# An expert layer behind windowed attention on 8 cores: one gather per expert matrix, and half of w1 kept as bf16 in DRAM

## The chip, the cores and the metric
The kernel runs on all 8 cores of one Trainium2 chip. Each core computes 1024 of the 8192 tokens with its own copy of all weights; the cores exchange nothing. The metric is the device time in microseconds of the slowest core.

## What is computed
One layer: windowed causal attention with 16 heads and a latent for keys and values, a layer norm, a routed feed-forward part with 32 experts (8 per token) beside a shared one, and a second layer norm. Cut to what matters here:

```python
mask = (ki <= qi) & ((qi - ki < 128) | (ki < 16))
out = softmax(where(mask, q @ k.T * scale, min)) @ v      # per head, 128 wide
x = layernorm(x + out @ Wo)
scores = sigmoid(x @ gate_w.T)        # choose 2 of 4 groups, then 8 of 32 experts
x_lat = x @ fc1_w.T                                       # 2048 -> 1024
h = relu(einsum('tl,eil->eti', x_lat, w1)) ** 2 * cw      # w1, w2: 32 x 1024 x 1024
y_lat = einsum('eti,eli->tl', h, w2)
x = layernorm(x + y_lat @ fc2_w.T + relu(x @ up.T) ** 2 @ down.T)
```

## The kernel before
Each engine has its own instruction list, written out by hand; semaphores tie them together. GpSimd issues every transfer that casts, gathers, scatters or adds, in one queue and in order; SyncE issues the plain ones. The weights lie in DRAM as f32 and are cast to bf16 by the transfer that loads them.

*Attention.* GpSimd loads x (x0b) and Wkv, then runs a loop over the heads. Head h waits until the q projection of head h-2 is done, then issues Wq, Wk and Wv of head h and one transfer of zeros into a slice of `xs`, the table in which each expert's tokens will be gathered (162 blocks of 128 rows, bf16, 1024 wide). TensorE projects head h+1 (k, then v, then q) between the score, transpose and value matmuls of head h. After the last head come three transfers of 4 MiB of zeros (the `yl` buffers, to which expert results are added), one for `meta`, and the first two tiles of Wo. The later ones wait for the Wo matmuls that free their buffer, and bring fc1 with them.

*Between.* Layer norm, gate, fc1, and on VectorE the routing. It ranks the experts by their token count; `widx` holds, for each rank, the rows of w1 and w2 to gather. An expert matrix is 1024 x 1024 in f32. Before, it is 512 rows of 2048, and four gathers of 128 rows fill `w1s` or `w2s` (2 MiB in bf16), with two buffers of each.

*Shared FFN.* Four quarters (`S4`), each of 8 up tiles (L507 on TensorE, 32 matmuls) and 16 down tiles (L520, 16 matmuls), weights in two buffers each (`ups`, `dns`). In quarters 1 and 2 GpSimd also scatters the tokens to `xs` (`send`), in quarter 3 it gathers w1 and w2 of the expert slots q = 0 and 1, one gather after each load of up and after each second load of down.

*Experts.* The slots q = 0 to 31 take the ranks from both ends (`ORDER`: 0, 31, 1, 30, ...), in units of up to four blocks; 47 units and 162 blocks in all. A unit is 64 matmuls with w1 (L552), the transposes of the next unit's tokens (L533), and 16 matmuls per block with w2 (L569). TensorE waits for s_w1 and s_w2 at the first unit of a slot. On GpSimd the unit loop issues half of w2 of slot q+1 before the first unit of slot q and the other half after its first two blocks, and w1 of slot q+2, into the buffer that slot q leaves, in pieces between the blocks of its last unit. `add_y` waits for the block's eviction and adds it into `yl` by an indirect transfer; it waits for the addition three blocks earlier. The loads of fc2 (fc2a, fc2b) go out in slots 30 and 31:

```python
for b in range(n):
    if u == LAST[q] and q + 2 < NE:
        for j in range(4 * b // n, 4 * (b + 1) // n):
            load_w1(q + 2, j)
    add_y(u, b)
    if w == 0 and 0 < q < NE - 1 and b < 2:
        load_w2(q + 1, 2 + b)
```

## Time and profile before

| | us |
|---|---|
| median of the 2 runs | 3117.4 |
| the runs | 2974.56, 3260.25 |
| span of the profiled execution (core 0, the slowest) | 2937.7 |
| spans of the 8 cores | 2898.1 to 2937.7 |
| attention, to the first Wo matmul | 561.13 |
| experts, TensorE from its first to its last w1 or w2 matmul | about 1484 to 2745 |

The profile is of one execution; its own time is not listed beside its span. The runs are timed without the profiler and from end to end, and the lower of them, 2974.56, is 36.9 us above the span. Lines (L552) are those of the kernel before. "DMA share" is the mean busy share of the core's 16 DMA engines and can exceed 1 a little, since packets overlap; "GB/s" is what they wrote, so that a load that casts f32 to bf16 has read twice that. PEclk is TensorE's granted clock as a share of 2.4 GHz. Times in windows count from the span's start.

### The profile page before, as it was taken

The page shows a single profiled execution, that of the slowest core. Times are in us where ns is not written, and L with a number is a line of the kernel's source. Part 1 is how long each engine was busy: PE and PEld are TensorE (multiplying, and loading weights), DVE is VectorE, ACT ScalarE, POOL GpSimd, SP SyncE. Part 2 cuts the span into 40 slices and gives each one's busy share as a digit, 9 for nine tenths or more (in the row PEclk, how much of TensorE's full clock was granted, in tenths as well). Part 3 has the DMA queues.
Part 4 walks back from the last instruction along what each step waited for, and adds up shares of the span by engine and source line. Part 5 has one row for each costly group of instructions (what it writes and reads, how often), then busy time and mean ns, then how long its engine had stood idle before and what let it go on. Part 6 is the DMA issues. An engine that isn't in the chain of part 4 may idle for free.

```text
span 2937.7 us, 37430 instructions; the slowest of 8 cores (2898.1 to 2937.7 us)
## 1 busy us (share of the span) xinstructions
PE 2432.2 (83%) x13008; PEld 1203.4 (41%) x13008; DVE 921.0 (31%) x1484; ACT 735.3 (25%) x1380; POOL 841.1 (29%) x759
## 2 busy tenths in 40 slices
PE   0889889795699876878798999999999989999391
PEld 0444444342554332333344444444455545444130
DVE  0133333214423102020233333333334433333337
ACT  0344444202112010202022232232233323332011
POOL 1011011001200245441213434434344444443103
PEclk9887777798589998999999999999999999999695
DMA  9544445660004686768649888888899999999802
GB/s 213 145 135 119 139 130 170 147 114 14 15 1 65 84 101 99 111 102 119 115 91 157 160 155 162 162 162 157 165 169 163 170 182 177 182 182 169 229 0 115
DMA packets 161123, 385.17 MB, mean 131 GB/s; under 512 B 48000, under 2 KB 53264, under 8 KB 160304
## 3 DMA queue, kind: packets, MB, share of 16 engines
q0 software_dynamic: 109120, 309.77, 60.5%
q1 hardware_dynamic: 51824, 73.00, 8.1%
q8 instruction: 114, 1.87, 0.3%
q14 instruction: 65, 0.53, 0.1%
HBM read 472.63 MB, written 165.38 MB: 217 GB/s over the span
## 4 chain that ended last, share of the span: by engine, by line
PE 64%; DMA 14%; DVE 6%; issue 6%; ACT 5%; another core or an unknown queue 3%; POOL 1%; SPq 1%; DVEq 0%; ACTq 0%; POOLq 0%
PE pA L552 15%; PE pB L569 9%; PE pC L569 9%; PE pA L507 6%; PE pA L339 5%; DMA ups<-up 4%; DMA dns<-dn 4%; DMA w2s<-w,widx 3%; PE pB L520 3%; PE pA L414 3%; PE pA L480 2%; ACT xT L738 2%; PE pB L466 2%; PE pT L533 2%
## 5 line engine op out<-in xcount | busy, mean ns | idle before, releaser
L552 PE MATMUL pA<-xT,w1s 128*128 128x512 bf16 (+23 forms) x3008 | 533.1, 336 | 9.9 <-ACT ub L749 7.6
L749 ACT ACTIVATE ub<-pA 128x512 f32<-128x512 f32 x376 | 224.1, 597 | 861.9 <-PE pA L552 840.8
L1176 POOL DMA_INDIRECT yl<-ysb,meta_i x162 | 266.8, 1647 | 568.2 <-DVE ysb L1012 404.3
L552 PEld LDWEIGHTS pA<-xT,w1s 128*128 128x128 bf16 x3008 | 278.3, 98 | 260.9 <-issue 17.4
L1003 DVE TENSOR_TENSOR hT<-ub 128x512 bf16<-128x512 f32 x376 | 259.1, 692 | 283.6 <-ACT ub L749 282.5
L569 PE MATMUL pB<-w2s,hT 128*128 128x512 bf16 x1296 | 297.0, 383 | 21.7 <-DMA w2s<-w,widx 20.6
L569 PE MATMUL pC<-w2s,hT 128*128 128x512 bf16 x1296 | 294.6, 381 | 6.6 <-DMA w2s<-w,widx 6.6
L507 PE MATMUL pA<-x1b,ups 128*128 128x512 bf16 x1024 | 242.6, 400 | 47.9 <-DMA ups<-up 47.9
L569 PEld LDWEIGHTS pB<-w2s,hT 128*128 128x128 bf16 x1296 | 126.3, 99 | 173.2 <-issue 28.2
L569 PEld LDWEIGHTS pC<-w2s,hT 128*128 128x128 bf16 x1296 | 126.1, 98 | 156.6 <-issue 9.4
L1012 DVE TENSOR_SCALAR ysb<-pB,meta_i 128x1024 f32<-128x1024 f32 x81 | 104.0, 1284 | 270.4 <-PE pB L569 270.4
L1108 POOL DMA_INDIRECT w1s<-w,widx x128 | 136.0, 1062 | 161.2 <-PE pA L552 106.4
L1012 DVE TENSOR_SCALAR ysb<-pC,meta_i 128x1024 f32<-128x1024 f32 x81 | 104.0, 1284 | 242.1 <-PE pC L569 242.1
L507 PEld LDWEIGHTS pA<-x1b,ups 128*128 128x128 bf16 x1024 | 103.2, 102 | 186.8 <-issue 81.2
L738 ACT ACTIVATE xT<-pT 128x1024 bf16<-128x1024 bf16 x162 | 155.0, 1023 | 79.9 <-PE pT L533 79.9
L520 PE MATMUL pB<-interb,dns 128*128 128x512 bf16 x512 | 128.2, 408 | 48.8 <-DMA dns<-dn 48.7
L993 DVE TENSOR_TENSOR acc<-acc,pB 128x1024 f32<-128x1024 f32 x32 | 39.1, 1221 | 404.7 <-PE pB L520 404.7
L1115 POOL DMA_INDIRECT w2s<-w,widx x128 | 137.4, 1074 | 39.1 <-issue 38.5
L724 ACT ACTIVATE ubuf<-pA 128x512 f32<-128x512 f32 x64 | 38.2, 597 | 439.7 <-PE pA L507 439.7
L339 PE MATMUL pA<-x0b,wqh 128*128 128x512 bf16 x512 | 139.9, 436 | 0.0
L520 PE MATMUL pC<-interb,dns 128*128 128x512 bf16 x512 | 119.0, 387 | 19.8 <-DMA dns<-dn 19.6
L1060 POOL DMA_DIRECT2D wqh<-wq x16 | 9.1, 571 | 436.0 <-PE pA L339 436.0
(183 smaller groups left out, 2515.2 us busy)
## 6 DMA issues: line engine op xcount, KB each, us to landing
xst<-xs SPq DMA_DIRECT2D x30, 1024.0 KB, 18.5
xs<-zero POOLq DMA_DIRECT2D x7, 2816.0 KB, 13.8
ups<-up POOLq DMA_DIRECT2D x32, 512.0 KB, 8.8
dns<-dn POOLq DMA_DIRECT2D x64, 256.0 KB, 4.8
yl<-zero POOLq DMA_DIRECT2D x3, 4096.0 KB, 43.2
yt<-yl SPq DMA_DIRECT2D x24, 512.0 KB, 16.6
xs<-zero POOLq DMA_DIRECT2D x5, 2304.0 KB, 12.4
xst<-xs SPq DMA_DIRECT2D x11, 768.0 KB, 8.6
```

The lines of the kernel that those rows point to most:

```text
L339: ins = t.matmul(pwin(b), wqh[sl][:, fc * 128:(fc + 1) * 128], x0b[:, fc * TH + 128 + w0:fc * TH + 640 + w0], start=(fc == 0), stop=(fc == ...
L507: ins = t.matmul(pwin(b), ups[sl][:, c * 128:(c + 1) * 128], x1b[:, c * 1024 + w0:c * 1024 + w0 + 512], start=(c == 0), stop=(c == DC - 1))
L520: ins = t.matmul(pwin(f"{b}.{wi}"), dns[sl][:, cl * 128:(cl + 1) * 128], interb[:, cl * 1024 + wi * 512:cl * 1024 + wi * 512 + 512], start ...
L552: ins = t.matmul(pwin(b)[:, 0:nc_u], w1s[sl][:, lc * 1024 + mi * 128:lc * 1024 + (mi + 1) * 128], xT[u % 2][:, lc * 512:lc * 512 + nc_u], ...
L569: ins = t.matmul(pwin(f"{pb}.{wi}"), hT[u % 2][:, ic * 512 + b * 128:ic * 512 + b * 128 + 128], w2s[sl][:, ic * 1024 + wi * 512:ic * 1024 ...
L738: s.activation(xT[u % 2][:, :].rearrange("p (l k) -> p l k", l=MC) [:, :, b * 128:(b + 1) * 128], PT[bt][:, :].rearrange("p (l k) -> p l k ...
L749: s.activation(ub[mi % 2][:, :], pwin(b), AF.Relu).then_inc(done[b], 1)
L1003: v.tensor_mul(hT[u % 2][:, mi * 512:mi * 512 + 512], ub[mi % 2][:, :], ub[mi % 2][:, :]).then_inc(s_ht, 1)
L1012: v.tensor_single_scalar(ysb[k % NYB][:, :], PS[pb][:, :], meta_f[:, 2 * k + 1:2 * k + 2], ALU.mult).then_inc(done[pb], 1)
L1108: g.indirect_dma_start(out=w1s[q % 2][:, j * 2048:(j + 1) * 2048], out_offset=None, in_=d_w1, in_offset=bass.IndirectOffsetOnAxis(ap=widx[ ...
L1115: g.indirect_dma_start(out=w2s[q % 2][:, j * 2048:(j + 1) * 2048], out_offset=None, in_=d_w2, in_offset=bass.IndirectOffsetOnAxis(ap=widx[ ...
L1176: g.indirect_dma_start(out=d_yl[k % NYL], out_offset=bass.IndirectOffsetOnAxis(ap=meta_i[:, 2 * k:2 * k + 1], axis=0), in_=ysb[k % NYB][:, ...
```

## The change
Each expert matrix is now 128 rows (w2: 8192 numbers; w1: two tables of 4096, one per half). w2 of a slot is one gather. w1 is two: the second half is gathered from f32 as before, the first half from `w1b`, a bf16 table in DRAM that the kernel writes itself. Four transfers per head, put between the loads of Wv and the zeros, read `w1p` (f32) and write `w1b`, 64 in all; GpSimd waits for them on a new semaphore, s_cast, before the first gather. The order on GpSimd also changes: all of w2 of the next slot goes out before the first unit, and all of w1 before the last block of the last unit. The constants behind `widx` and the layout of the inputs follow.

```diff
-    d_w1 = nc.dram_tensor("w1", [NE * 512, 2048], F32, kind="ExternalInput").ap()
-    d_w2 = nc.dram_tensor("w2", [NE * 512, 2048], F32, kind="ExternalInput").ap()
+    d_w1p = nc.dram_tensor("w1p", [NE * 128, 4096], F32, kind="ExternalInput").ap()
+    d_w1 = nc.dram_tensor("w1", [NE * 128, 4096], F32, kind="ExternalInput").ap()
+    d_w1b = nc.dram_tensor("w1b", [NE * 128, 4096], BF16, kind="Internal").ap()
+    d_w2 = nc.dram_tensor("w2", [NE * 128, 8192], F32, kind="ExternalInput").ap()
...
-        step(v.tensor_scalar(perm, perm, 512.0, None, ALU.mult))
-        step(v.tensor_tensor(widx[:, :].rearrange("p (r j) -> p r j", j=4),
-                             perm.unsqueeze(2).to_broadcast([128, NE, 4]),
-                             pj.unsqueeze(1).to_broadcast([128, NE, 4]), ALU.add))
+        step(v.tensor_scalar(perm, perm, 128.0, None, ALU.mult))
+        step(v.tensor_tensor(widx[:, :], perm, pj.to_broadcast([128, NE]), ALU.add))
...
             g.dma_start(wvh[sl][:, :], d_wv[h]).then_inc(s_wv[sl], 16)
+            for e in (2 * h, 2 * h + 1):
+                for j in range(2):
+                    g.dma_start(d_w1b[e * 128:(e + 1) * 128, j * 2048:(j + 1) * 2048],
+                                d_w1p[e * 128:(e + 1) * 128, j * 2048:(j + 1) * 2048]
+                                ).then_inc(s_cast, 16)
...
-        def load_w1(q, j):
-            c = 4 * ORDER[q] + j
+        def load_w1(q):
+            c = ORDER[q]
             g.indirect_dma_start(
-                out=w1s[q % 2][:, j * 2048:(j + 1) * 2048], out_offset=None, in_=d_w1,
+                out=w1s[q % 2][:, 0:4096], out_offset=None, in_=d_w1b,
                 in_offset=bass.IndirectOffsetOnAxis(ap=widx[:, c:c + 1], axis=0),
                 bounds_check=last_w, oob_is_err=False).then_inc(s_w1[q % 2], 16)
-
-        def load_w2(q, j):
-            c = 4 * ORDER[q] + j
             g.indirect_dma_start(
-                out=w2s[q % 2][:, j * 2048:(j + 1) * 2048], out_offset=None, in_=d_w2,
+                out=w1s[q % 2][:, 4096:8192], out_offset=None, in_=d_w1,
+                in_offset=bass.IndirectOffsetOnAxis(ap=widx[:, c:c + 1], axis=0),
+                bounds_check=last_w, oob_is_err=False).then_inc(s_w1[q % 2], 16)
+
+        def load_w2(q):
+            c = ORDER[q]
+            g.indirect_dma_start(
+                out=w2s[q % 2][:, :], out_offset=None, in_=d_w2,
                 in_offset=bass.IndirectOffsetOnAxis(ap=widx[:, c:c + 1], axis=0),
                 bounds_check=last_w, oob_is_err=False).then_inc(s_w2[q % 2], 16)
...
                         g.wait_ge(s_xs, 16 * 128)
-                    if mi < 4:
-                        load_w1(0, mi)
-                    else:
-                        load_w2(0, mi - 4)
+                        g.wait_ge(s_cast, 16 * 64)
+                    if mi == 0:
+                        load_w1(0)
+                    if mi == 4:
+                        load_w2(0)
...
-                    if mo < 8:
-                        load_w1(1, mo // 2)
-                    else:
-                        load_w2(1, mo // 2 - 4)
+                    if mo == 1:
+                        load_w1(1)
+                    if mo == 9:
+                        load_w2(1)
...
-                load_w2(q + 1, 0)
-                load_w2(q + 1, 1)
+                load_w2(q + 1)
...
-                if u == LAST[q] and q + 2 < NE:
-                    for j in range(4 * b // n, 4 * (b + 1) // n):
-                        load_w1(q + 2, j)
+                if u == LAST[q] and q + 2 < NE and b == n - 1:
+                    load_w1(q + 2)
                 add_y(u, b)
-                if w == 0 and 0 < q < NE - 1 and b < 2:
-                    load_w2(q + 1, 2 + b)
```

GpSimd's list at heads 0 and 1, before:

```order
L1060 DMA wqh_77<-wq 128x2048
L1061 DMA wkh_73<-wk 128x512
L1062 DMA wvh_75<-wv 128x512
L1067 DMA xs<-zero 128x8x1024
L1060 DMA wqh_78<-wq 128x2048
L1061 DMA wkh_74<-wk 128x512
L1062 DMA wvh_76<-wv 128x512
L1067 DMA xs<-zero 128x10x1024
```

The same heads in the changed kernel (w1p is the f32 half, w1b the bf16 table):

```order
L1061 DMA wqh_77<-wq 128x2048
L1062 DMA wkh_73<-wk 128x512
L1063 DMA wvh_75<-wv 128x512
L1066 DMA w1b<-w1p 128x2048 x4
L1073 DMA xs<-zero 128x8x1024
L1061 DMA wqh_78<-wq 128x2048
L1062 DMA wkh_74<-wk 128x512
L1063 DMA wvh_76<-wv 128x512
L1066 DMA w1b<-w1p 128x2048 x4
L1073 DMA xs<-zero 128x10x1024
```

Four casts per head now stand between the weights of a head and its zeros, and so ahead of the next head's weights.

GpSimd's list in the last quarter of the shared FFN, up tiles, before (slot 0's buffers are w1s_116 and w2s_118):

```order
L1142 DMA ups_93<-up 128x2048
L1108 DMA w1s_116<-w,widx 128x2048
L1142 DMA ups_94<-up 128x2048
L1108 DMA w1s_116<-w,widx 128x2048
L1142 DMA ups_93<-up 128x2048
L1108 DMA w1s_116<-w,widx 128x2048
L1142 DMA ups_94<-up 128x2048
L1108 DMA w1s_116<-w,widx 128x2048
L1142 DMA ups_93<-up 128x2048
L1115 DMA w2s_118<-w,widx 128x2048
L1142 DMA ups_94<-up 128x2048
L1115 DMA w2s_118<-w,widx 128x2048
```

The same place in the changed kernel:

```order
L1152 DMA ups_93<-up 128x2048
L1114 DMA w1s_116<-w1b,widx 128x4096
L1118 DMA w1s_116<-w,widx 128x4096
L1152 DMA ups_94<-up 128x2048
L1152 DMA ups_93<-up 128x2048
L1152 DMA ups_94<-up 128x2048
L1152 DMA ups_93<-up 128x2048
L1125 DMA w2s_118<-w,widx 128x8192
L1152 DMA ups_94<-up 128x2048
L1152 DMA ups_93<-up 128x2048
```

The eight gathers between the loads of up have become three, in two places. Likewise for slot 1 between the loads of dn.

GpSimd's list where slots 0 and 1 end, before (slot 1, with buffers 117 and 119, has two blocks):

```order
L1108 DMA w1s_116<-w,widx 128x2048
L1176 DMA yl<-ysb_128,meta_i 1024x1024
L1108 DMA w1s_116<-w,widx 128x2048
L1176 DMA yl<-ysb_129,meta_i 1024x1024
L1115 DMA w2s_118<-w,widx 128x2048 x2
L1108 DMA w1s_117<-w,widx 128x2048 x2
L1176 DMA yl<-ysb_126,meta_i 1024x1024
L1115 DMA w2s_118<-w,widx 128x2048
L1108 DMA w1s_117<-w,widx 128x2048 x2
L1176 DMA yl<-ysb_127,meta_i 1024x1024
L1115 DMA w2s_118<-w,widx 128x2048
L1115 DMA w2s_119<-w,widx 128x2048 x2
```

The same place in the changed kernel:

```order
L1187 DMA yl<-ysb_128,meta_i 1024x1024
L1114 DMA w1s_116<-w1b,widx 128x4096
L1118 DMA w1s_116<-w,widx 128x4096
L1187 DMA yl<-ysb_129,meta_i 1024x1024
L1125 DMA w2s_118<-w,widx 128x8192
L1187 DMA yl<-ysb_126,meta_i 1024x1024
L1114 DMA w1s_117<-w1b,widx 128x4096
L1118 DMA w1s_117<-w,widx 128x4096
L1187 DMA yl<-ysb_127,meta_i 1024x1024
L1125 DMA w2s_119<-w,widx 128x8192
```

All of slot 2's w2 (w2s_118) now stands before the first addition of slot 1, where half of it stood behind; its w1 (w1s_116) went from four places into one, before the last block of slot 0.

## Rows read from the trace of the kernel before

**Rows 1.** page part 2, 40 slices of the span in tenths.

```profile
PE   0889889795699876878798999999999989999391
DMA  9544445660004686768649888888899999999802
```

**Rows 2.** windows: us, busy PE, PEld, DVE, ACT, POOL; PEclk, DMA share, GB/s.

```profile
0.00:98.00 98.00, 20.09 (x105) 9.79 (x106) 1.29 (x6) 4.25 (x7) 9.07 (x17) 1.00 1.00 222
127.00:480.00 353.00, 314.43 (x1910) 157.98 (x1909) 121.84 (x519) 163.02 (x504) 34.92 (x52) 0.77 0.46 128
...
187.70:195.50 7.80, 5.95 (x51) 3.44 (x49) 3.52 (x15) 4.97 (x16) 0.00 (x0) 0.78 1.05 374
500.00:536.00 36.00, 33.79 (x191) 16.49 (x190) 11.72 (x50) 14.42 (x45) 0.00 (x0) 0.77 1.03 310
2530.00:2700.00 170.00, 156.44 (x955) 80.53 (x954) 63.99 (x77) 53.76 (x78) 74.54 (x59) 0.98 1.03 178
```

**Rows 3.** DMA from 181 to 208 us, one head: packets, MB, share; one issue.

```profile
q0 software_dynamic: 1152, 3.67, 48.1%
...
xs<-zero POOLq DMA_DIRECT2D x1, 2816.0 KB, 13.4
```

**Rows 4.** GpSimd's waits, whole span: us in total, times, longest.

```profile
POOL wqh L1060 <- PE pA L339: 436.0, 14, 117.5
...
POOL yl L1176 <- DMA yl<-ysb,meta_i: 87.2, 14, 13.9
```

**Rows 5.** TensorE's waits from 1480 to 2765 us.

```profile
PE pT L533 <- ACT xT L738: 45.1, 69, 0.9
PE pB L569 <- DMA w2s<-w,widx: 20.6, 3, 9.8
...
PE pC L569 <- DMA w2s<-w,widx: 6.6, 2, 4.4
```

**Rows 6.** GpSimd's DMA queue from 561 to 706 us, Wo and fc1.

```profile
q0 software_dynamic: 2592, 11.54, 46.4%
```

**Rows 7.** GB/s in 40 slices from 500 to 536 us.

```profile
GB/s 309 341 337 341 346 341 373 332 373 355 355 346 341 328 328 360 341 332 355 355 355 355 350 350 332 314 337 296 246 237 223 196 209 146 196 237 241 205 332 355
```

**Rows 8.** Wo's tile woh (landing of its 16 loads), GpSimd's and TensorE's timeline.

```profile
DMA to landing us min/median/max: 5.0/6.3/59.0
...
488.76 1.62 POOL L1082 DMA_DIRECT2D woh<-wo  x2
...
561.13 15.43 PE L414 MATMUL pA<-ao,woh 128*128 128x512 bf16 x64 [0.73 <-ACT ao L660]
```

**Rows 9.** TensorE's waits from 1330 to 1484 us, the last quarter.

```profile
PE pB L520 <- DMA dns<-dn: 13.9, 7, 3.2
PE pA L507 <- DMA ups<-up: 12.2, 6, 4.0
PE pC L520 <- DMA dns<-dn: 4.5, 2, 3.3
```

**Rows 10.** TensorE's timeline at three waits for w2s: start us, us, what, idle before.

```profile
1588.89 4.89 PE L569 MATMUL pB<-w2s,hT 128*128 128x512 bf16 x16 [9.82 <-DMA w2s<-w,widx]
...
2400.10 5.30 PE L569 MATMUL pC<-w2s,hT 128*128 128x512 bf16 x16 [4.42 <-DMA w2s<-w,widx]
2405.23 3.62 PE L569 MATMUL pB<-w2s,hT 128*128 128x512 bf16 x16
...
2725.87 6.41 PE L569 MATMUL pB<-w2s,hT 128*128 128x512 bf16 x16 [9.17 <-DMA w2s<-w,widx]
```

**Rows 11.** windows without and with such a wait, columns as in rows 2.

```profile
1600.00:1607.00 7.00, 7.00 (x34) 3.14 (x32) 2.77 (x3) 0.60 (x1) 4.29 (x4) 1.00 1.02 163
2725.00:2733.00 8.00, 7.13 (x21) 2.71 (x22) 0.54 (x1) 0.00 (x0) 0.00 (x0) 0.59 1.11 200
```

**Rows 12.** GpSimd's timeline before the last wait.

```profile
2687.11 0.95 POOL L1194 DMA_DIRECT2D fc2a<-fc  x1 [5.06 <-PE pA L552]
...
2700.98 1.04 POOL L1115 DMA_INDIRECT w2s<-w,widx  x1 [0.30 <-issue]
```

More of the change, by code:

```diff
@@ L97, in build_nc @@
     slots = sb("slots", [128, 64], I32, 70688)
-    widx = sb("widx", [128, NE * 4], I32, 70944)
+    widx = sb("widx", [128, NE], I32, 70944)
     msrc_i = sb("msrc_i", [128, 128], I32, 71456)
@@ L227, in build_nc @@
     s_zero = sem("s_zero")
+    s_cast = sem("s_cast")
     s_xs = sem("s_xs")
@@ L544, in tensor_prog @@
             if w == 0:
-                t.wait_ge(s_w1[sl], 64 * gen)
+                t.wait_ge(s_w1[sl], 32 * gen)
             for b in range(n):
@@ L560, in tensor_prog @@
             if w == 0:
-                t.wait_ge(s_w2[sl], 64 * gen)
+                t.wait_ge(s_w2[sl], 16 * gen)
             for b in range(n):
@@ L785, in routing @@
         back, tri4 = cst[:, 64:96], cst[:, 96:112]
-        pj, tok = cst[:, 112:116], cst[:, 116:124]
+        pj, tok = cst[:, 112:113], cst[:, 116:124]
         read_out(v, ("gate",))
@@ L1099, in gpsimd_prog @@
         last_w = g.alloc_register("last_w")
-        g.reg_mov(last_w, NE * 512 - 1)
+        g.reg_mov(last_w, NE * 128 - 1)
         last_slot = g.alloc_register("last_slot")
@@ L1295, in _prep_weights @@
                 .transpose(0, 3, 2, 1).reshape(16, 128, 4096))
-    w["w1"] = f(i["L0_ffn_w1"].reshape(32, 1024, 8, 128).transpose(0, 3, 2, 1)
-                .reshape(16384, 2048))
+    w1 = (i["L0_ffn_w1"].reshape(32, 1024, 8, 128).transpose(0, 3, 2, 1)
+          .reshape(4096, 8192))
+    w["w1p"] = f(w1[:, 0:4096])
+    w["w1"] = f(w1[:, 4096:8192])
     w["w2"] = f(i["L0_ffn_w2"].reshape(32, 1024, 8, 128).transpose(0, 3, 2, 1)
-                .reshape(16384, 2048))
+                .reshape(4096, 8192))
     w["ident"] = np.eye(128, dtype=np.float32).astype(ml_dtypes.bfloat16)
@@ L1310, in _prep_weights @@
     cst[:, 96:112] = (g4[None, :] < g4[:, None]).reshape(16)
-    cst[:, 112:116] = k[:, None] * 4 + g4[None, :]
+    cst[:, 112] = k
     cst[:, 116:124] = np.arange(8)[None, :] * 128 + k[:, None]
```

## The prediction, made before the changed kernel was run
> **What bounds the kernel now.** I read the page's slices first, then windows by stage, then what TensorE waits for, then the DMA queues. In [rows 1] TensorE is busy for 83% of the span, and the slices of the DMA engines fall into two kinds: about half busy during attention (slices 2 to 7), nearly full in the expert stage (slices 21 to 38). So the change takes work from the full stretch and puts it, with more bytes than it saves, into the half-empty one. The prediction is a sum of three stretches: attention up to the first Wo matmul, the last quarter of the shared FFN, and the experts.
>
> Attention: between 127 and 480 us the DMA engines are busy 0.46 of the time [rows 2]. One head takes 27 us of TensorE and 13.0 us of the DMA engines (48.1% of 27 us, 3.67 MB written, [rows 3]). GpSimd only waits there (436 us for TensorE's q projections, [rows 4]), so issuing is free.
>
> Experts: of its idle time there TensorE spends 45.1 us on the xT evictions, which the change leaves alone, and 27.2 us (20.6 and 6.6, five waits) on w2 gathers [rows 5]. Whatever the DMA engines' share, that is nearly all a faster gather can return. From 2530 to 2700 us the engines are full (1.03), yet TensorE is busy 156.44 of 170 us [rows 2]: it is still the bound, with the DMA just behind.
>
> **Term 1, the 64 casts.** Each reads 1 MiB of f32 and writes 0.5 MiB of bf16, DRAM to DRAM: 0.524 MB written, 1.573 MB of DRAM traffic. The trace has no such transfer, so its price c is bounded from both sides.
> From below: the nearest rows are the casting loads of Wo and fc1, 11.54 MB written in 46.4% of 145 us, so 67.3 us, 5.83 us per MB [rows 6]; that makes c = 3.06 us.
> From above: add the write as a second step. Zero filling alone writes DRAM at 374 GB/s in one head's burst, so 1.40 us, together 4.46 us; and that rate falls to 310 when all the cores fill the yl buffers at once [rows 2], so the whole is stretched by 374/310, to c = 5.4 us.
> In between stands the memory itself. While all cores write zeros, the slices of that window mostly read 330 to 355 GB/s [rows 7], with the DMA engines never free. In the first 98 us, 222 GB/s arrive [rows 2]; 8.5 MB of those 21.8 MB come from f32 of twice the size, so the memory gives 309 GB/s. After the change each head has 1.57 MB of weights to read, 2.9 MB of zeros to write [rows 3] and 6.3 MB of cast traffic, 10.8 MB in 27.3 us, or 394 GB/s. No stretch of this trace sustains that. At 350 GB/s a cast costs 4.5 us.
> The Trainium skill (HBM Reference, Specifications) puts the share of one core, with both cores of a pair streaming, at about 358 GB/s; by that an estimate for c is 4.4 us, and the trace's 330 to 355 agrees.
>
> What the cover is: in today's trace the first Wo matmul starts at 561.13 us, and its weights were issued at 488.76 and landed 59.0 us later, at 547.8 [rows 8]. The DMA work before that landing is 98 us at the start (share 1.00), 0.46 x 353 = 162 us for 13 heads, 13 us for the last, and some 52 us for the yl zeros and the first Wo load: 325 us. So 236 us of engine time are idle, and the delay is 64 c - 236, not below nothing. c = 3.06 gives 196 us, all hidden: 0. c = 4.5 gives 288, a delay of 52. c = 5.4 gives 110. By bytes alone (30 MB at the start, 60 MB for heads 2 to 15, 12.8 MB of zeros and meta, 1 MB of Wo, 101 MB of casts, 204 MB at 350 GB/s) it is 584 us and a delay of 23. The loads of weights don't fill the memory, so something between applies; I go nearer to the 52, since the queue is served in order and can't pair a load with a cast: **+45 us**, which is c = (236 + 45)/64 = 4.4; ends 0 and +110.
> Where it shows: one queue serves everything that GpSimd issues in order, so the casts and zeros of head h-1 stand ahead of the weights of head h. Wk has one head (27 us) from issue to use, of which landing takes about 7. With 13.0 + 4 x 4.4 = 30.6 us of work per head against 27.3, the queue falls behind by 3.3 us a head, and from about head 7 TensorE waits at the k projection, some 25 us in all; the other 20 are a wait for the first Wo load, behind the yl zeros. The start is safe: heads 0 and 1 add 35 us of casts behind Wkv, which has landed by then. The added wait on s_cast comes at 1325 us, 700 us after the last cast: nothing.
>
> **Term 2, gathers into expert slots 0 and 1 beside the last quarter of up and dn.** Today 16 gathers of 0.5 MB stand one at a time between the weight loads; the waits there are 13.9, 12.2 and 4.5, together 30.6 us [rows 9]. The change puts them down in four heaps: w1 costs 6.1 us for the f32 half and about 3.1 for the bf16 half (1.05 MB at 310 to 374 GB/s), 9.2; w2 12.2. A load of up has the 32 matmuls of the tile before as cover, 7.1 us (twice sixteen, [rows 10]), and needs at least 5.0, as Wo's of the same size [rows 8], so the two heaps ahead of it cost about 7 and 10; one of dn has sixteen matmuls, 3.5 us, and is half the size, some 4 us, so 10 and 13. With the rest of the waits of dn (about 7, since six of eight gaps lose their gather) this is 47 us against 30.6. Fewer pauses mean fewer restarts at the low clock. I take **+10**, ends 0 and +17.
>
> **Term 3, the experts.** The late w2 gathers go out in one piece at the start of the unit before, no longer after that unit's first two blocks. The waits are 9.82, 4.42 and 9.17 us in the shown cases [rows 10]. Behind each, sixteen matmuls take 4.89, 5.30 and 6.41 us against 3.62: the granted clock, 1.00 in a stretch without such a pause, is 0.59 over the last one [rows 11], so the engine runs at 1.2 GHz, not 2.4, for a while after it has stood idle. That adds 1.27 + 1.68 + 2.79 = 5.7 us. The last case is clearest: w2's last quarter is issued at 2700.98, after fc2a at 2687.11 with 2 MiB [rows 12]; in the new order all of it precedes fc2a. The bf16 half also takes 6.1 - 3.1 = 3.0 us per expert from the DMA engines, 96 us of the full stretch. Against it: w1 for two experts on is now issued whole at the last block. At the tightest (an expert of two blocks in between) it has about 23 us, and 9.2 are needed; w2 behind it has about 37 and lands at 25. The yl additions stand behind a heap of up to 12.2 us; GpSimd waits 87.2 us for them today [rows 4] with four buffers, without holding TensorE. 27.2 + 5.7 = 33, less 2 for some new wait: **-31**. Ends: +10 if the heaps do hold the additions, -45 if the emptier queue also removes small pauses. The 160 gathers less save GpSimd about 1.06 us each, on an engine that waits: nothing.
>
> **Sum.** The span of the profiled execution is 2937.7 us; the lower of the two runs shown is 2974.56, which leaves 36.9 us around the span. 2974.6 + 45 + 10 - 31 = **2999 us**, 0.8% above. The median of the two runs, 3117.4, lies between 2974.56 and 3260.25 and is not what these rows describe. A measurement of this kernel can tell about 2% (60 us) from no change.
>
> **Rivals.**
> A, the casts hide. If c stays at 3.06 us, attention costs nothing. For it: 236 us idle, and zeros at 374 GB/s in a burst. Against it: 394 GB/s are needed on every core. Time 2974.6 + 0 + 5 - 31 = 2949, chance 0.26.
> B, the cast is slow. If reading and writing DRAM hold an engine one after the other under a full memory, c = 5.4, attention +110, and the time is 2974.6 + 110 + 10 - 31 = 3064, 3.0% slower. It decides from 64 c - 236 = 81, which is c = 4.95 us. For it: no row excludes it, and weights lie first in a queue that never empties. Against it: the casting loads of Wo and fc1 read 343 GB/s (2 MB in 5.83 us) while they write SBUF, without a second step. Chance 0.28.
> The Trainium skill (DMA: Bandwidth & Descriptors, Latency and other measured facts) has copies between HBM tensors at 207 to 214 GB/s per direction; for 1.049 MB that is an estimate of 5.1 us, +90 us of attention, which speaks for B.
> C, the heaps win over the saving: the experts return nothing and attention costs 45: 3030, chance 0.07.
> D, the DMA stretch was holding TensorE more than its waits say, while the casts hide: 2974.6 - 60 or more, 2915 or less. TensorE's idle list speaks against it; chance 0.04.
> The forecast has 0.35. Its own range is 2975 to 3025.
>
> **The numbers.** The range is from just below A, 2940, to just above B, 3072. Faster by over 2% is D, 0.04. Slower by over 2% is B and a little of C, 0.30. The rest, 0.66, is within 2%.
>
> **What would show it.** Right: the DMA share in attention near 1.0 and the heads stretched from 27.3 to about 30 us from head 7 on, TensorE waiting for wkh and for the first woh, about 45 us in all; the expert stage shorter by about 31 us with no wait for w2s; its DMA share below 0.95. A is right if heads stay at 27.3 us. B is right if the late heads take some 34 us or the first Wo matmul starts after 641 us. Wrong in kind: waits for w1s in the experts, a wait of GpSimd on s_cast, or up and dn waiting for over 50 us in the last quarter.

## The result, and the profile after

The changed kernel took 3018.5 and 3022.92 us, median 3020.71, against the forecast of 2999. Its ratio to the kernel before is 1.0188, interval 1.0112 to 1.0264; further runs on another chip (r1_after below) gave 1.0222, 1.0178 to 1.0266. The ratio is not the quotient of the two medians, because the median of before holds one disturbed execution (3260.25); against 2974.56 alone it would be 1.0155. So the change costs about 2% (1.9 and 2.2% by the two ratios), where 0.8% was forecast. The time lies inside the stated range. But the prediction took its 0.8% for less than a measurement can tell from no change, and the interval of the ratio lies wholly above 1.

Where the time went, as medians over the eight cores of each trace, in us (stage borders are first matmuls on TensorE; "tail" is from the last w2 matmul to the first fc2 matmul; r0_before is a second profile of the kernel before):

| | before | after | r0_before | r1_after |
|---|---|---|---|---|
| attention, first Wkv matmul to first Wo matmul | 482.4 | 565.3 | 482.4 | 576.7 |
| shared FFN, first up to first w1 matmul | 599.6 | 617.0 | 616.9 | 628.7 |
| its last quarter alone | 155.3 | 171.4 | 154.9 | 171.5 |
| experts, first w1 to last w2 matmul | 1253.5 | 1224.7 | 1262.6 | 1224.1 |
| tail | 49.7 | 52.4 | 49.6 | 53.2 |
| span | 2925.6 | 3003.1 | 2954.3 | 3022.7 |

Attention lost 83 to 94 us, its forecast was 45; the last quarter lost 16 to 17, forecast 10; the experts returned 29 to 38, forecast 31. Only the first is far off.

The page's slices of the changed kernel (slowest core, core 1), to be held against [rows 1]:

```profile
PE   0977877779569988876779999999999999999481
DMA  9999999976000467677643888877777899999902
GB/s 209 160 169 169 170 172 166 197 206 108 7 14 8 67 85 114 111 107 104 112 77 92 161 170 170 168 154 161 157 152 163 171 184 189 204 185 181 238 0 112
```

In the first eight slices the DMA engines now read 9 everywhere, and TensorE fell from 8s and 9s mostly to 7s. Three slices, now 11 to 13, are empty, as three were before. The same in numbers, windows of the changed kernel (columns as in [rows 2]):

```profile
127.00:480.00 353.00, 274.46 (x1580) 134.96 (x1579) 102.22 (x434) 136.36 (x421) 51.33 (x86) 0.72 1.01 171
...
2530.00:2700.00 170.00, 159.25 (x988) 82.71 (x987) 68.91 (x82) 54.22 (x80) 57.81 (x42) 1.00 0.94 195
```

Attention: DMA share 1.01 where it was 0.46, TensorE 40 us less busy in the same 353. Each head writes the 3.67 MB of [rows 3] and 2.10 MB of casts; 5.77 MB at 171 GB/s is 33.7 us per head on average, against 27.3 before and the 30 of the forecast. Experts: share 0.94, the forecast said under 0.95, and the granted clock is 1.00.

What TensorE waited for from 100 to 660 us in the changed kernel (line, what it waited for, us in total, times, longest):

```profile
PE pA L317 <- DMA wkh<-wk: 66.9, 12, 14.4
...
PE pA L417 <- DMA woh<-wo: 6.3, 1, 6.3
```

TensorE's timeline at five k projections and the first Wo matmul (start us, us, what, idle before it and its releaser):

```profile
153.49 1.90 PE L317 MATMUL pA<-kvb,wkh 128*128 128x512 bf16 x8
...
195.31 3.57 PE L317 MATMUL pA<-kvb,wkh 128*128 128x512 bf16 x8 [14.44 <-DMA wkh<-wk]
...
236.35 3.57 PE L317 MATMUL pA<-kvb,wkh 128*128 128x512 bf16 x8 [11.35 <-DMA wkh<-wk]
...
307.92 3.57 PE L317 MATMUL pA<-kvb,wkh 128*128 128x512 bf16 x8 [4.35 <-DMA wkh<-wk]
...
337.55 1.90 PE L317 MATMUL pA<-kvb,wkh 128*128 128x512 bf16 x8
...
650.59 9.63 PE L417 MATMUL pA<-ao,woh 128*128 128x512 bf16 x35 [6.33 <-DMA woh<-wo]
```

The wait is the one foretold, a k projection waiting for Wk, and it comes early: at 195 us, which is the projection of head 3 (heads are counted from 0), not of head 7. Twelve such waits make 66.9 us. On this core, core 1, the first Wo matmul moved from 556.60 in the trace of before to 650.59, by 94 us, and 66.9 + 6.3 = 73 of them are these waits. For the rest, eight matmuls take 3.57 us behind a wait and 1.90 without one, and the granted clock from 127 to 480 us is 0.72 where it was 0.77 [rows 2]. Over all cores TensorE's busy time in attention, for the same work, grew from 425 to 446 us (medians).

Why it begins at head 3 shows in the stretch before it. The same window of core 1 (columns as in [rows 2]), before:

```profile
100.00:127.00 27.00, 23.41 (x156) 12.05 (x154) 1.35 (x4) 9.12 (x24) 2.70 (x4) 1.00 0.09 16
```

and in the changed kernel:

```profile
100.00:127.00 27.00, 23.85 (x162) 12.55 (x160) 0.00 (x0) 8.08 (x21) 1.13 (x3) 1.00 1.04 152
```

Before, the queue had done the first two heads' transfers by then (DMA share 0.09); now the casts and zeros of heads 0 and 1 are still under way (1.04). The last zeros of head 1 land at 148.4 us, where they landed at 101.6. So the queue enters the loop 47 us late, and Wk of head 3, issued at 153.19, lands 41.78 us later, as the first of these lines of the chain says (start, issue to landing):

```profile
153.19 41.78 DMA wkh<-wk
...
265.91 41.77 DMA wkh<-wk
...
364.73 32.35 DMA wkh<-wk
...
556.40 37.12 DMA wkh<-wk
```

The forecast had landing at about 7 us of 27 before; in these lines 32 to 42 us go by, with the casts and zeros of the head before ahead of it in the queue. From one k projection to the next it is 41.8 us at heads 2 to 3 and 41.0 at the next, but 27.8 to 34.9 from 308 us on: the heads are not stretched evenly. TensorE's waits in the last quarter, 1415 to 1590 us, to be held against [rows 9]:

```profile
PE pB L523 <- DMA dns<-dn: 28.7, 7, 11.3
PE pA L510 <- DMA ups<-up: 16.6, 4, 8.0
...
PE pC L523 <- DMA dns<-dn: 0.9, 1, 0.9
```

Together 46.2 us; the prediction had worked out 47 against 30.6. The longest waits grew from 4.0 us (up) and 3.3 (dn) to 8.0 and 11.3: fewer gathers, larger heaps. And in the experts, 1560 to 2830 us, against [rows 5]:

```profile
PE pT L536 <- ACT xT L741: 44.8, 68, 1.1
PE pB L523 <- DMA dns<-dn: 12.5, 3, 9.9
PE pA L555 <- ACT ub L752: 11.8, 22, 1.6
```

No wait for w2s is left; the dns row belongs to the end of the shared FFN.

### The profile page after: what moved, and what is told of

Same layout as the page of the kernel before. It is cut to its first block, busy times and chain, and to the rows that moved or that the text cites. A ratio compares the mean times of both kernels' runs of the same rounds, so it can differ in the third digit from the quotient of the medians.

```text
span 3021.3 us, 37335 instructions; the slowest of 8 cores (2979.1 to 3021.3 us)
## 1 busy us (share of the span) xinstructions
PE 2451.3 (81%) x13008; PEld 1207.2 (40%) x13008; DVE 919.9 (30%) x1484; ACT 736.4 (24%) x1380; POOL 698.2 (23%) x663
## 4 chain that ended last, share of the span: by engine, by line
PE 62%; DMA 19%; issue 5%; DVE 5%; ACT 4%; another core or an unknown queue 3%; SPq 1%; POOL 1%; DVEq 0%; ACTq 0%; POOLq 0%
PE pA L555 17%; PE pB L572 9%; PE pC L572 9%; DMA wkh<-wk 8%; DMA dns<-dn 5%; PE pA L510 5%; DMA ups<-up 3%; PE pB L523 3%; PE pA L342 3%; PE pA L417 3%; PE pA L483 2%; ACT xT L741 2%; PE pB L469 2%; PE pT L536 2%
## 5 line engine op out<-in xcount | busy, mean ns | idle before, releaser
L1187 POOL DMA_INDIRECT yl<-ysb,meta_i x162 | 258.0, 1592 | 856.0 <-DVE ysb L1013 597.1
L523 PE MATMUL pB<-interb,dns 128*128 128x512 bf16 x512 | 137.3, 429 | 71.5 <-DMA dns<-dn 71.5
L741 ACT ACTIVATE xT<-pT 128x1024 bf16<-128x1024 bf16 x162 | 154.9, 1023 | 90.5 <-PE pT L536 90.1
L910 DVE COPY pTe<-pT 128x256 bf16<-128x256 bf16 x128 | 37.3, 292 | 337.5 <-ACT pTe L658 337.5
L523 PE MATMUL pC<-interb,dns 128*128 128x512 bf16 x512 | 121.2, 392 | 20.9 <-DMA dns<-dn 20.7
L536 PE MATMUL pT<-ident,xst 128*128 128x128 bf16 x1296 | 92.5, 220 | 46.1 <-ACT xT L741 44.8
L417 PE MATMUL pA<-ao,woh 128*128 128x512 bf16 x512 | 113.5, 383 | 11.8 <-DMA woh<-wo 11.8
```

The lines of the kernel that those rows point to most:

```text
L417: ins = t.matmul(pwin(b), woh[sl][:, c * 128:(c + 1) * 128], ao[:, c * 1024 + w0:c * 1024 + w0 + 512], start=(c == 0), stop=(c == DC - 1))
L523: ins = t.matmul(pwin(f"{b}.{wi}"), dns[sl][:, cl * 128:(cl + 1) * 128], interb[:, cl * 1024 + wi * 512:cl * 1024 + wi * 512 + 512], start ...
L536: ins = t.transpose(PT[bt][:, lc * 128:(lc + 1) * 128], xst[u % 2][:, b * 1024 + lc * 128: b * 1024 + lc * 128 + 128], ident[:, :])
L741: s.activation(xT[u % 2][:, :].rearrange("p (l k) -> p l k", l=MC) [:, :, b * 128:(b + 1) * 128], PT[bt][:, :].rearrange("p (l k) -> p l k ...
L1187: g.indirect_dma_start(out=d_yl[k % NYL], out_offset=bass.IndirectOffsetOnAxis(ap=meta_i[:, 2 * k:2 * k + 1], axis=0), in_=ysb[k % NYB][:, ...
```

## The experiments

The theory to be tested was that the 64 casts are the whole loss of attention, by a price of about 5.2 us each; the rivals, that the new order on GpSimd or the long gathers cost it. Behind that stood two theories of the price: M, the DRAM that two cores share is full, and E, a transfer from DRAM to DRAM holds its engine for the read and then for the write. The runs come from several chips: r1_after, e1_order, e2_casts and m1 from one, r0_before, m2, e3_place and e4_split from a second, m3_alone and e5_three from a third. Ratios are against the kernel before on the same chip; stages are compared across chips where they have to be.

**The changed kernel again (r1_after).** No edit.

> The changed kernel again, as the yardstick for its parts on this chip. Theory M (the DRAM of a pair of cores is full while they cast) and theory E (a transfer from DRAM to DRAM holds a DMA engine longer than one into SBUF, neighbour or not) both expect it 1 to 3% slower than before, attention up by 75 to 93 us, w2s never waited for.

Median 3055.18 us, ratio 1.0222 (1.0178 to 1.0266). Attention 576.7, experts 1224.1. The loss repeats, on another chip.

**The order and the long gathers without the casts (e1_order).**

```diff
-            for e in (2 * h, 2 * h + 1):
-                for j in range(2):
-                    g.dma_start(d_w1b[...], d_w1p[...]).then_inc(s_cast, 16)
...
-                out=w1s[q % 2][:, 0:4096], out_offset=None, in_=d_w1b,
...
-                out=w1s[q % 2][:, 4096:8192], out_offset=None, in_=d_w1,
+                out=w1s[q % 2][:, :], out_offset=None, in_=d_w1,
```

> The change without its casts: w1 is one f32 table of 128 rows of 8192 per expert, one gather per matrix, issued where the changed kernel issues it. If attention's loss comes from the casts alone, the first Wo matmul starts at 561 us plus or minus 3. If the experts' gain comes from the order of the gathers, TensorE has under 5 us of waits for w2s and the stretch is 20 to 33 us shorter; if it comes from the bf16 half, under 10 us of it is left. The last quarter of up and dn costs about 10 us more than before. Time: order theory 0.985 to 0.997 of before; bf16 theory 1.000 to 1.010.

Ratio 1.0061 (1.0024 to 1.0098). Attention is back at 482.3 us: the casts are all of its loss. The last quarter is 176.5, 22 us over before, where 10 were expected. The experts took 1247.0, 15.6 less than r0_before and 23 more than with the bf16 half. Neither theory of the experts holds whole: the waits for w2s are gone, as the order theory has it, but the stretch is 16 us shorter and not 20 to 33, and the time lies where the bf16 theory put it. (Against e2_casts below, on the same chip and with the gathers as before, it is 22 us shorter.) Why 23 more than with the bf16 half shows in TensorE's waits of e1_order (core 1, 1510 to 2770 us):

```profile
PE pT L533 <- ACT xT L738: 45.3, 70, 0.9
PE pA L552 <- ACT ub L749: 29.8, 21, 7.7
...
PE pA L552 <- DMA w1s<-w,widx: 1.3, 1, 1.3
```

The same view of r1_after (core 0, 1602 to 2829 us):

```profile
PE pT L536 <- ACT xT L741: 44.0, 67, 0.9
PE pA L555 <- ACT ub L752: 7.6, 16, 1.0
```

A wait for `ub` of up to 7.7 us is no eviction's own time (0.6 us). ScalarE fills `ub` and VectorE empties it, and VectorE also writes `ysb`, which an addition must have read before. VectorE's waits for additions in the same windows, e1_order (core 1):

```profile
DVE ysb L1010 <- DMA yl<-ysb,meta_i: 119.8, 23, 9.8
```

and r1_after (core 0):

```profile
DVE ysb L1013 <- DMA yl<-ysb,meta_i: 14.2, 3, 6.3
```

In the trace of before there is no such wait in the experts. Of the 29.8 us of `ub` above, 28.0 stand beside or within 3 us behind one of them. On core 4 of the same run, where the wait for `ub` reached 6.1, a w2 matmul waited 3.6 us for `ysb` itself. Over all cores (medians) the waits for `ub` are 20.9 us against 7.6, those for `ysb` 4.0 against none, and TensorE's busy time, at a granted clock of 0.990 against 0.996, is 5.7 us longer: that makes up the 23. So the late additions are seen. That they are late because they stand behind a heap of f32 in GpSimd's queue is argued from the order of that queue; no run moved the heap alone. The tail is longer too: 60.2 us here against 49.6.

**The casts without the rest (e2_casts).** Before, with the 64 casts in the same place; nothing reads their result, w1 is gathered from f32 as before.

```diff
             g.dma_start(wvh[sl][:, :], d_wv[h]).then_inc(s_wv[sl], 16)
+            for e in (2 * h, 2 * h + 1):
+                for j in range(2):
+                    g.dma_start(d_w1b[...], d_w1p[...]).then_inc(s_cast, 16)
```

> The kernel before plus the 64 casts, whose result nothing reads; the gathers stay as before. Both theories: the first Wo matmul starts 75 to 93 us later, the rest of the program as before, time 1.025 to 1.032 of before. If part of attention's loss came from something else in the change, it is below 60 us here.

Ratio 1.0267 (1.0172 to 1.0363). Attention 573.7 us, +91; the shared FFN 616.6 and the experts 1268.9, as before. TensorE's wait for Wk has the same size as in the changed kernel (58.8 us and 54.6 at the median of the cores), here on core 4:

```profile
PE pA L317 <- DMA wkh<-wk: 65.3, 10, 10.6
```

The parts do not simply add up: 0.6% for e1_order and 2.7% here are more than the 2.2% of r1_after. What is in neither is the bf16 half, which needs the casts and the gathers together; against e1_order, r1_after returns 23 us in the experts, 12 in the shared FFN and 7 in the tail.

**The transfers by themselves (m1).** A kernel of its own: no attention and no experts, only groups of one kind of transfer, each waited for, on all 8 cores at once.

```python
# groups: 16 casting loads; 16 casts DRAM to DRAM; 32 f32 copies; 32 stores;
# 16 gathers with rows of 8 KB; 4 with rows of 32 KB; 16 of bf16;
# the gathers of 8 KB with every row out of bounds on odd cores; casts and stores in turn
for i in range(16):
    g.dma_start(d_b[i * 128:(i + 1) * 128, :], d_a[i * 128:(i + 1) * 128, :]
                ).then_inc(sems[1], 16)
g.wait_ge(sems[1], 16 * 16)
```

> Transfers alone, each group waited for before the next, all 8 cores at once; nothing of the reference is computed. Groups: 16 casting loads of 1 MiB f32 into SBUF; 16 casts DRAM to DRAM; 32 f32 copies of 0.5 MiB DRAM to DRAM; 32 stores of 0.5 MiB; gathers of f32 rows of 8 KB (16), of 32 KB (4), of bf16 rows of 8 KB (16); the gathers of 8 KB again, with every row out of bounds on the odd cores, so that the even ones have no neighbour; casts and stores in turn. Theory M: a cast takes 1.57 MB at 340 GB/s, 4.6 us, a copy 3.1 us, a store 1.5 us, a cast with its store 6.2 us. Theory E: a cast takes 5.1 us or more, a copy 2.5 us at 207 GB/s each way, a cast with its store 6.5 us or more. A casting load takes 3.1 us by both; without a neighbour 2.6 by M and 3.1 by E. One gather of 32 KB rows costs within 5% of four of 8 KB rows, 12.2 us; 1 MiB of bf16 rows 2.6 to 3.1 us.

Windows of m1, core 0, in that order without the last but one (the columns: us, VectorE, GpSimd, PEclk, DMA share, GB/s written):

```profile
5.00:57.00 52.00, 0.00 (x0) 7.14 (x14) 1.00 1.04 160
62.00:136.00 74.00, 0.00 (x0) 4.41 (x10) 1.00 0.98 106
142.00:241.00 99.00, 0.00 (x0) 12.26 (x25) 1.00 0.94 163
247.00:291.00 44.00, 0.00 (x0) 12.79 (x25) 1.00 1.01 355
297.00:345.00 48.00, 0.00 (x0) 12.80 (x13) 1.00 1.02 167
352.00:398.00 46.00, 0.00 (x0) 0.11 (x1) 1.00 1.01 171
405.00:452.00 47.00, 0.00 (x0) 11.91 (x12) 1.00 0.98 332
510.00:600.00 90.00, 0.00 (x0) 14.05 (x27) 1.00 0.96 176
```

And where its groups begin, timeline of GpSimd:

```profile
3.49 8.65 POOL L45 DMA_DIRECT2D buf<-a  x16 [2.79 <-DMA idxs<-idx]
58.63 7.78 POOL L50 DMA_DIRECT2D b<-a  x16 [46.49 <-DMA buf<-a]
137.96 16.30 POOL L55 DMA_DIRECT2D f<-a  x32 [71.54 <-DMA b<-a]
```

Sixteen casts take 79.3 us from issue to the next group, 4.96 us each, and a casting load into SBUF of the same f32 megabyte 55.1/16 = 3.45. By DRAM traffic (a cast reads twice what it writes) the groups are at 320, 318, 326, 355, 334, 342 and 332 GB/s: within 12% of each other, with pure stores at the top. Rows of 32 KB gain 171 against 167 on this core and 0 to 4% over the eight, so the length of rows is worth little here. A cast with a store behind it moves 352 (176 written, as much again read), so the two overlap a little: 95.6/16 = 5.98 us a pair, against 4.96 + 1.56. The copy (3.28 us) and the pair lie nearer to M's 3.1 and 6.2 than to E's 2.5 and 6.5; the cast lies between M's 4.6 and E's 5.1. The group left out above, gathers on the even cores alone, decided nothing: the odd cores were through with their part after 21 us and went on to the casts, and the even ones took 3.29 us a gather where M expected 2.6 and E 3.1.

**M or E, first try (m2).** The m1 groups with pauses of VectorE work between them, and with the odd cores ahead by half a period, so that each even core would run its group while its neighbour stood still.

```diff
+            for i in range(80):
+                v.tensor_copy(zg[:, :], zf[:, :]).then_inc(s_c, 1)
+                v.wait_ge(s_c, 80 * k + i + 1)
```

> Transfers alone, once more, but the odd cores run about 100 us ahead and pauses stand between the groups, so that in each group a core has the DRAM to itself while its neighbour pauses; nothing of the reference is computed. Groups: 16 casts DRAM to DRAM; 16 casting loads; 24 f32 copies; 32 stores; 16 gathers of bf16 rows. With the neighbour at work they took 4.9, 3.3, 3.2, 1.5 and 3.3 us each. Theory M (the memory of the pair is full): a cast falls to 3.3 us or less, a copy to 2.6 or less, a casting load to 2.7. Theory E (a transfer between DRAM and DRAM holds the engine): a cast stays at 4.4 us or more, a copy at 2.5 us or more, while load and store fall or stay.

It told nothing of a core alone: the odd cores were ahead by 134 us, and a group with its pause took about 126, so each group met the neighbour's next one. What it has instead is casts beside a neighbour that loads: 3.84 us a cast (61.5/16), less than the 4.96 beside a neighbour that casts.

**M or E, again (m3_alone).** Pauses of 110 copies, and a shorter lead, so that each group falls into the neighbour's pause. It leaves out all computation, as m1 does.

> The groups of the run before, but with the lead and the pauses set so that a core's groups fall into its neighbour's pauses (there the neighbour's next group overlapped them, so it told nothing of a core alone). Nothing of the reference is computed. Theory M: a cast alone takes 3.3 us or less, an f32 copy 2.6 or less, a casting load 2.7, a store 1.3. Theory E: a cast stays at 4.4 us or more and a copy at 2.5 or more.

Windows of m3_alone, core 0: casts, casting loads, f32 copies, stores, bf16 gathers (columns as for m1):

```profile
223.00:265.00 42.00, 0.00 (x0) 7.84 (x16) 1.00 0.95 200
353.00:395.00 42.00, 0.00 (x0) 8.47 (x16) 1.00 1.01 200
484.00:525.00 41.00, 0.00 (x0) 11.74 (x24) 1.00 0.94 307
614.00:658.00 44.00, 0.00 (x0) 16.76 (x32) 1.00 0.98 379
748.00:790.00 42.00, 0.00 (x0) 15.67 (x16) 1.00 0.97 397
```

With the neighbour still, the casts write 200 GB/s over the window where they wrote 106, and the copies 307 where they wrote 163: a cast takes 2.6 us, about half its price, and no more than a casting load, which writes the same 200. If the write were a second step on the engine (E), a cast would be dearer than a load here. It is not, so E falls. One core alone moves 600 GB/s of DRAM traffic with casts and 614 with copies, two together 2 x 318 and 2 x 326, hardly more. So the two cores of a pair share something that these kinds fill. Stores and bf16 gathers, which move each byte through DRAM once, gain less from an idle neighbour: 379 for 355 and 397 for 332. All this is as M has it. That what they share is the memory itself, and no path to it, isn't shown; and it has no single limit, since two cores together reach 2 x 355 with stores and 2 x 352 with casts and stores in turn.

**The casts where the queue has room (e3_place).** Two casts per head, the other 32 behind the last load of Wo, where the DMA engines stood idle.

```diff
-            for e in (2 * h, 2 * h + 1):
-                for j in range(2):
-                    g.dma_start(d_w1b[...], d_w1p[...]).then_inc(s_cast, 16)
+            for i in range(2 * h, 2 * h + 2):
+                cast_w1(i)
...
+        for i in range(2 * NH, 64):
+            cast_w1(i)
         produced(g, ("wo", DC - 1, 1))
```

> The changed kernel with two casts per head instead of four, the other 32 issued behind the last Wo load, where the DMA engines stood idle until the first up tile. By the price found (a cast is 4.9 to 5.1 us of the queue, 236 us of it are free in attention) 32 casts cost 163 us and hide: the first Wo matmul at 561 to 566 us. The other 32 take 160 us of the 200 from there to the first up tile: nothing there. Time 0.985 to 0.995 of before. If instead the delay grows with any cast (each one holds the weights behind it), attention is still 30 us or more longer and the time is 1.000 or more.

Ratio 0.9909 (0.9867 to 0.995): faster than before by 0.9%, and so faster than the change by about 3%. The DMA slices of its page:

```profile
DMA  9888888769924685867546888888888899999802
```

One window of attention on core 4, its slowest (columns as in [rows 2]):

```profile
127.00:480.00 353.00, 309.28 (x1885) 158.06 (x1910) 121.77 (x519) 163.07 (x504) 48.86 (x78) 0.77 0.85 167
```

Slices 11 to 13, empty in the changed kernel, now read 9, 2 and 4, and attention has a share of 0.85: 13.0 + 2 x 5.2 = 23.4 of 27.3 us is 0.86. The first Wo matmul comes 482.5 us after the first of Wkv, as before.

**The first slots in pieces (e4_split).** This is e3_place, with slots 0 and 1 gathered in seven pieces each between the loads of up and dn, by 13 more small steps on VectorE for their row numbers.

```diff
-                    if mi == 0:
-                        load_w1(0)
-                    if mi == 4:
-                        load_w2(0)
+                    if mi == 0:
+                        part_w1b(0)
+                    elif mi < 3:
+                        part_w1(0, mi - 1)
+                    elif mi >= 4:
+                        part_w2(0, mi - 4)
```

> The same, and slots 0 and 1 are gathered in seven pieces each between the loads of up and dn instead of three; 13 small VectorE steps are added for their indices. If the heaps of the changed order cost the last quarter, up and dn together are 10 to 25 us shorter than in the variant before it and the time is 0.978 to 0.988 of before. If its cost came from something else, there is no difference beyond 5 us.

Ratio 0.9894 (0.986 to 0.9928), no different from e3_place, so the expected 0.978 to 0.988 was missed. Its last quarter took 157.6 us, 11 less than e3_place's 168.8 and 3 over before: the heaps are most of what term 2 costs. In the sum it doesn't show: the whole shared FFN took 631.7 us against 627.0, and from core to core it differs by 40 us and more in either run.

**How the delay grows (e5_three).** This is e3_place with 48 casts in attention, 3 per head, and 16 behind Wo.

> The changed kernel with three casts per head in attention and 16 behind the last Wo load. If the delay is the queue's overflow, 64 c - 236 with c = 5.16 from the run with four per head (94 us), 48 casts give 12 us: the first Wo matmul at 565 to 580. If each cast delays by itself (1.47 us each, 94/64), it is at 630.

One execution, 3001.75 us beside 2953.48 for before. Attention 499.1, so 16.7 us late. What TensorE of core 1 waited for in attention (90 to 600 us):

```profile
PE pA L317 <- DMA wkh<-wk: 13.1, 4, 5.3
```

The same view of core 1 from 1480 us on:

```profile
PE pA L555 <- ACT ub L752: 50.9, 38, 4.2
```

The first bears out the overflow of term 1: 32 casts cost 0, 48 cost 16.7, 64 cost 83 to 94. Each cast delaying by itself would have cost some 70 at 48. With (delay + 236)/n the price is 5.27 us for 48 and 4.98, 5.11 and 5.16 for the three traces with 64. The second is why the whole was slow: on cores 0 and 1, one pair, the experts took 1267 and 1289 us, on the other six 1223.4 to 1226.3. Core 7 of r1_after had 1250 and 25.9 us of the same wait. It is not the chain of e1_order: on none of these three cores does VectorE wait for an addition in the experts. What holds `ub` there is open.

**Before again (r0_before).** No edit, one execution, on the chip of e3_place and e4_split.

> The kernel before, profiled on this chip, so that stretches can be compared with the variants. If the chip is the reason that its stretches seemed shorter than those of the variant with casts alone, the shared FFN takes 610 to 620 us and the experts 1260 to 1270 here, against 600 and 1254 in the first profile.

2969.89 us with a slowest span of 2968.3, so 1.6 us lie outside the span. TensorE's waits in its experts (core 0, 1497 to 2763 us):

```profile
PE pB L569 <- DMA w2s<-w,widx: 26.4, 5, 10.9
PE pA L552 <- ACT ub L749: 7.6, 16, 1.0
PE pC L569 <- DMA w2s<-w,widx: 3.6, 2, 3.1
```

## Why the prediction was wrong

**Term 1, +45, failed by its size.** What shows was right: DMA share near 1 in attention, TensorE waiting for wkh, then for the first woh, the overflow 64 c - 236. What failed is the price of a cast, c = 4.4 us: it measured 4.96 alone and 5.0 to 5.3 by the delays, and the delay was 83 to 94 us. Two things were in it. The rate of 350 was read from a stretch in which all cores only write zeros [rows 7], and taken for traffic that mostly reads f32; m1 has 355 for stores alone but 318 for casts and 320 for casting loads. Of the two rows of reading that the prediction had, 343 GB/s in the loads of Wo and fc1 [rows 6] and 309 in the first 98 us [rows 2], the second was the better guide, and it was worked out and then passed over. And the sum was drawn down towards the account by bytes, 584 us and a delay of 23. By bytes at 320 GB/s, which is what a head's 10.8 MB in 33.7 us make, the same 204 MB take 637 us, 53 more, and the delay is 77: the account by bytes was good, its rate was not. Each tenth of a microsecond in c is worth 6.4 us, since it is counted 64 times.

**"The start is safe" failed too**, a step that had no term in the sum. It looked at Wkv alone, which indeed is there when TensorE begins at 76.8 us, but the casts of heads 0 and 1 push everything behind them: the queue was 47 us late when the loop began, and the slack of Wk, 20 us, was gone at head 3. After that, 13.0 + 4 x 5.2 = 33.8 us per head is 6.5 behind a head where 3.3 had been worked out. "From about head 7" had neither.

**Rival B was right in its price and its sign for attention, by another mechanism.** It set c at 5.4 and +110, from a read and a write that hold an engine in turn. m3_alone excludes that; what is full is something that two cores share. Its own signs came, heads of 33.7 us on average and the first Wo matmul after 641 us (650.59). Its total, 3064, was 43 us too high, 27 of them because attention lost 83 and not 110.
The Trainium skill (DMA: Bandwidth & Descriptors, Latency and other measured facts) led to an estimate of 5.1 us for the cast, and the casts here agree (4.96 to 5.3). Plain f32 copies, of which the section speaks, do not: it has 207 to 214 GB/s per direction, m1 163 with the neighbour copying too and m3_alone 307 with it idle. There the measurement decides, and that the estimate for the cast came so near is partly luck.
The Trainium skill (HBM Reference, Specifications) has about 358 GB/s per core with both of a pair streaming; the stores of m1 agree (355), its casts and casting loads stay 10% under it (318 and 320), and that tenth is the larger part of the miss in c.

**Rival A** (the casts hide) falls with the first wait; but in its place at 32 casts, e3_place, it is what happens. **Rival C** doesn't hold: the experts returned in full. **Rival D** doesn't hold either: of the 38 us that the experts returned between r0_before and r1_after, 29 are waits for w2s and 9 are busy time of TensorE at the higher clock (medians of the cores), so that nothing is left for a hidden hold, let alone 60 us.

**Term 2, +10, was right in its working and low in its number.** Its waits are 46.2 us where 47 were worked out against 30.6; that is 16, of which the prediction took only 10, for fewer restarts at the low clock. The last quarter lost 16 to 17 us, so the discount was wrong, within the ends of 0 to 17; e4_split returns 11. What the sum left out is the tail, +3 to +4. There TensorE waits for `ybf`, the sums of the yl buffers (44.8 us against 39.9 in the first two profiles), and not for fc2's loads; in the chain of the changed kernel the last addition takes 12.59 us to land.

**Term 3, -31, was right in kind.** No wait for w2s is left and the granted clock stays at 1.00, as said. The stage returned 29 us between the first two profiles and 38 between r0_before and r1_after. e1_order splits the latter, with profiles from two chips: -15.6 by the order alone (-22 against e2_casts, on the same chip), -23 by the bf16 half, with which the additions are not held. The prediction had that as an end of its range ("if the heaps do hold the additions") and as no part of the sum. Six of r1_after's cores lie between 1222 and 1227 us, with no wait for a gather left. No wait on s_cast shows.

**The base.** "36.9 us around the span" was no such thing: r0_before has 1.6. The profiled execution of before was simply faster than the two runs shown. The sum was made on 2974.6, a time within 0.4% of the 2984.93 and 2982.94 that before had on two other chips. That the time missed by 22 us only, while the stages missed by about 50, and so fell into the forecast's own range of 2975 to 3025, is partly luck: by the ratio, the kernel before took 3020.71/1.0188 = 2965 us there, 10 less than the base. The rest is open; a sum of medians by stage is not the time of the slowest core.

So: +45 + 10 - 31 = +24 was forecast, and the traces have 94 + 12 - 38 + 4 = +72 between r0_before and r1_after by stages (the 12 is the shared FFN as a whole), or 83 + 17 - 29 + 3 = +74 between the first two profiles. Of the 48 us between 24 and 72, 49 are in term 1. The ratio 1.0222 is 66 us of 2984.93, the median of before beside r1_after, and the spans of r0_before and r1_after say 68; the +77 of the first two spans is larger than their ratio, since the profiled execution of before was quicker than those timed.

## What to carry to other kernels

When work is moved to a stretch whose DMA engines stand half idle, count what it reads and writes in DRAM against what two cores of a pair share, at a rate read from a stretch with the same mix, and not from the fastest burst. A queue hides transfers until its idle time is used up and then passes nearly every microsecond on, so the number moved in is a size to be tuned: here 32 casts were free, 48 and 64 were not (an estimate of the limit is 236/5.2 = 45), and 32 with the rest in the next gap beat both kernels. Count also the backlog with which the stretch begins. Large gathers take fewer instructions and hardly less time, and small transfers behind them in the same queue come late: the waits for up and dn grew by 16 us here.

## What was not expected of the hardware

- A casting transfer from DRAM to DRAM costs 2.6 us for 1 MiB of f32 while the neighbouring core is idle, 3.84 while it loads and 4.96 while it casts too; a casting load costs 2.6 and 3.45. An idle neighbour is worth most to transfers that touch DRAM twice.
- The traffic of a pair stays near 640 GB/s for casts, copies and casting loads (2 x 318, 326, 320), but reaches 2 x 355 with stores; one core alone reaches 600 to 614 with casts and copies.
- Casts and stores in turn move 352 GB/s of traffic, casts alone 318. Attention, with casts and zeros in blocks, has 320. Whether turning about would gain there was not tried.
- Rows of 32 KB instead of 8 KB gain 0 to 4% in a gather (171 against 167 GB/s on core 0).
